# Second layer norm: per-token factors from row transfers through HBM in place of broadcast matmuls

### What does this kernel compute?

```python
def _layernorm(x, axis=-1, eps=1e-5):
    m = jnp.mean(x, axis=axis, keepdims=True)
    v = jnp.var(x, axis=axis, keepdims=True)
    return (x - m) / jnp.sqrt(v + eps)
# x: (2, 4096, 4096)
x = x + einsum('bsk,nk->bsn', _layernorm(x), weight * block_mask)
n = _layernorm(x)                                   # the second norm
logits = n @ W_router.T                             # 8 experts, top 2 of the softmax
h  = einsum('nd,erd->ner', n, A)                    # LoRA A, rank 16
out = n @ W_base.T + b_base + einsum('ner,eor->no', h * combine[:, :, None], B) * 2.0
x = x + out
```

### What was edited?

In the second norm the two matmuls for each factor against a diagonal matrix (`broadcast(1)`), the diagonals themselves and the copies of the banks are gone. Instead SyncE writes four rows of the copied sums (sum of x for two halves of the tokens, sum of squares for two halves) into a scratch in HBM, and reads each back with one transfer that repeats it on all 128 partitions. ScalarE and VectorE then compute variance, deviation, reciprocal and product for 1,024 tokens on all partitions. The turned sums and their small factors stay, for the router. The order of VectorE's and ScalarE's work changes with it. The first norm is computed as before.

```diff
+    rows = nc.dram_tensor("sum_rows", [4, 512], F32, kind="Internal").ap()
...
+        sbc = ln2f[:, 1024:3072]
+        msq = ln2f[:, 3072:4096]
...
         def prog_sync(y):
...
+            y.wait_ge(sSc, 2)
+            for i, row in enumerate((8, 40, 64, 96)):
+                y.dma_start(rows[i:i + 1, :], ssb[1][row:row + 1, :]).then_inc(sRo, 16)
+            y.wait_ge(sRo, 64)
+            for i in range(4):
+                y.dma_start(sbc[:, 512 * i:512 * (i + 1)],
+                            rows[i:i + 1, :].broadcast_to([128, 512])).then_inc(sRw[i], 16)
...
         def prog_scalar(a):
...
             deviation(1)
-            copy_halves(1)
+            a.wait_ge(sRw[0], 16)
+            a.wait_ge(sRw[1], 16)
+            a.activation(msq, sbc[:, 0:1024], AF.Square, scale=1.0 / D).then_inc(sMe, 1)
+            a.activation(nbc[:, 0:T], sbc[:, 0:1024], AF.Copy, scale=1.0 / D).then_inc(sMe, 1)
+            a.wait_ge(sV2, 1)
+            a.activation(rbc[:, 0:T], sbc[:, 1024:2048], AF.Sqrt, bias=eps[:]).then_inc(sD2, 1)
             a.wait_ge(sDf, 1)
             a.activation(rt[:, 5, :], rt[:, 4, :], AF.Exp).then_inc(sEx, 1)
...
         def prog_vector(v):
...
             v.tensor_tensor(r3(4), r3(2), over_e(mx_t), op=ALU.subtract).then_inc(sDf, 1)
+            for i in (2, 3):
+                v.wait_ge(sRw[i], 16)
+            v.wait_ge(sMe, 1)
+            v.scalar_tensor_tensor(sbc[:, 1024:2048], sbc[:, 1024:2048], 1.0 / D, msq,
+                                   op0=ALU.mult, op1=ALU.subtract).then_inc(sV2, 1)
...
             own(v.tensor_tensor(r3(8), r3(3), r3(7), op=ALU.add))
+            v.wait_ge(sD2, 1)
+            own(v.reciprocal(rbc[:, 0:T], rbc[:, 0:T]))
+            v.wait_ge(sMe, 2)
+            own(v.scalar_tensor_tensor(nbc[:, 0:T], nbc[:, 0:T], -1.0, rbc[:, 0:T], op0=ALU.mult, op1=ALU.mult))
             v.wait_ge(sEx, 1)
...
-            copy_halves(1)
             v.tensor_copy(cexp.rearrange("p (t c r) -> p t c r", c=8, r=16),
                           r3(0).unsqueeze(3).broadcast_to([128, 8, 8, 16])).then_inc(sCx, 1)
...
         def prog_tensor(t):
...
             ins.then_inc(sA, 1)
-            broadcast(1)
...
                     t.wait_ge(sAe, 1)
                     t.wait_ge(sCx, 1)
-                    t.wait_ge(sCa, 4)
-                    t.wait_ge(sCv, 4)
```

More of the change, by code:

```diff
@@ L79, in build_core_program @@
         ssb = [ln1f[:, 0:512], ln2f[:, 0:512]]
-        dg = [ln1f[:, 1024:3072], ln2f[:, 1024:3072]]
+        dg = ln1f[:, 1024:3072]
+        sbc = ln2f[:, 1024:3072]
+        msq = ln2f[:, 3072:4096]
         bp = xflat[:, 8192:8192 + D]
@@ L122, in build_core_program @@
         sAe = e(nc.semaphore("lora_a_psum_free"))
+        sRo = e(nc.semaphore("x1_sum_rows_out"))
+        sRw = [e(nc.semaphore(f"x1_sum_row{i}_spread")) for i in range(4)]
+        sMe = e(nc.semaphore("x1_mean_squares_ready"))
+        sV2 = e(nc.semaphore("x1_variance_spread_ready"))
+        sD2 = e(nc.semaphore("x1_deviation_spread_ready"))
         sDf = e(nc.semaphore("router_difference_ready"))
@@ L219, in deviation, with copy_halves @@
                 a.activation(sd_t, var_t, AF.Sqrt, bias=eps[:]).then_inc(sSd, 1)
-            def copy_halves(r):
-                a.wait_ge(sBc, 4 * r + 1)
+            def copy_halves():
+                a.wait_ge(sBc, 1)
                 a.activation(rbc[:, 0:512], pS[:], AF.Copy).then_inc(sCa, 1)
-                a.wait_ge(sBc, 4 * r + 3)
+                a.wait_ge(sBc, 3)
                 a.activation(nbc[:, 0:512], pS[:], AF.Copy).then_inc(sCa, 1)
             deviation(0)
-            copy_halves(0)
+            copy_halves()
             for n in range(NT):
@@ L283, in stats, with diagonals @@
                 own(v.reciprocal(rstd_t, sd_t))
+            def diagonals():
                 own(v.scalar_tensor_tensor(nmr_t, mean_t, -1.0, rstd_t, op0=ALU.mult, op1=ALU.mult))
-                d3 = dg[r].rearrange("p (s t c) -> p s t c", s=2, c=128)
+                d3 = dg.rearrange("p (s t c) -> p s t c", s=2, c=128)
                 idv = idf[:].unsqueeze(1).broadcast_to([128, 8, 128])
@@ L290, in stats, with copy_halves @@
                                 op=ALU.mult).then_inc(sDg, 1)
-            def copy_halves(r):
-                v.wait_ge(sBc, 4 * r + 2)
+            def copy_halves():
+                v.wait_ge(sBc, 2)
                 v.tensor_copy(rbc[:, 512:1024], pM[:]).then_inc(sCv, 1)
-                v.wait_ge(sBc, 4 * r + 4)
+                v.wait_ge(sBc, 4)
                 v.tensor_copy(nbc[:, 512:1024], pM[:]).then_inc(sCv, 1)
-                v.wait_ge(sCa, 2 * r + 2)
-                v.wait_ge(sCv, 2 * r + 2)
+                v.wait_ge(sCa, 2)
+                v.wait_ge(sCv, 2)
             def evict1(n):
@@ L330, in prog_vector @@
             stats(0)
-            copy_halves(0)
+            diagonals()
+            copy_halves()
             own(v.memset(X1[:, :, T:TC], 1.0))
@@ L441, in turn_stats, with broadcast @@
                 ins.then_inc(sLt, 1)
-            def broadcast(r):
+            def broadcast():
                 for s in range(2):
-                    t.wait_ge(sDg, 2 * r + s + 1)
+                    t.wait_ge(sDg, s + 1)
                     for h, bank in ((0, pS), (1, pM)):
                         if s == 1:
-                            t.wait_ge(sCa if h == 0 else sCv, 2 * r + 1)
-                        t.matmul(bank[:], onesf[:], dg[r][:, 1024 * s + 512 * h:1024 * s + 512 * (h + 1)],
+                            t.wait_ge(sCa if h == 0 else sCv, 1)
+                        t.matmul(bank[:], onesf[:], dg[:, 1024 * s + 512 * h:1024 * s + 512 * (h + 1)],
                                  start=True, stop=True, skip_group_check=True).then_inc(sBc, 1)
@@ L480, in prog_tensor @@
                     if n == 1 and kt == 16:
-                        broadcast(0)
+                        broadcast()
                     if n == 1 and kt == 24:
```

### Where does the old version spend its time?

One profiled execution on the slowest core, in us unless ns is written; L12 is line 12 of the kernel. 1 busy time (PEld: TensorE's weight loads), 2 busy tenths in 40 slices (PEclk: granted clock), 3 DMA queues, 4 the chain that ended last, 5 costly groups with the idle time before them and its releaser, 6 DMA issues.

```text
span 1050.8 us, 15289 instructions; the slowest of 8 cores (1047.2 to 1050.8 us)
## 1 busy us (share of the span) xinstructions
PE 976.6 (93%) x6666; PEld 629.5 (60%) x6666; DVE 436.0 (41%) x475; ACT 71.7 (7%) x73; POOL 81.8 (8%) x118
## 2 busy tenths in 40 slices
PE   0636899999999999999998999999999999999998
PEld 0213466666666666666665666666666666666665
DVE  3021865556655566656634142222222222212223
ACT  1632100000000000000001000000000000000000
POOL 6000111101011100111000000000000000000000
PEclk9978999999999999999999899999999999999999
DMA  9999699889988899888646065655556545566521
GB/s 139 171 165 169 104 173 169 148 142 156 146 145 147 139 147 146 143 145 147 102 81 111 10 123 119 121 108 94 105 116 121 112 92 104 115 121 117 90 71 44
DMA packets 36691, 129.21 MB, mean 123 GB/s; under 512 B 2704, under 2 KB 3472, under 8 KB 36624
## 3 DMA queue, kind: packets, MB, share of 16 engines
q0 software_dynamic: 31008, 111.16, 66.0%
q1 hardware_dynamic: 5616, 17.07, 4.3%
HBM read 222.59 MB, written 16.78 MB: 228 GB/s over the span
## 4 chain that ended last, share of the span: by engine, by line
PE 91%; DMA 4%; another core or an unknown queue 2%; DVE 1%; POOL 1%; issue 1%; ACTq 0%; ACT 0%; DVEq 0%; POOLq 0%
PE pslot L416 85%; DMA X<-xt_in 4%; PE pstat L430 1%; PE pslot L530 1%; PE pslot L549 1%; POOL X L175 1%; PE pmisc L449 0%; PE pstat L449 0%; DVE W L268 0%; ACTq L553 0%; PE pmisc L424 0%; PE pmisc L438 0%; DVE uu__52 L305 0%; DVE tt__51 L307 0%
## 5 line engine op out<-in xcount | busy, mean ns | idle before, releaser
L416 PE MATMUL pslot<-X,W 128*128 128x342 bf16 x6144 | 924.7, 310 | 40.5 <-DMA X<-xt_in 34.0
L416 PEld LDWEIGHTS pslot<-X,W 128*128 128x128 bf16 x6144 | 598.2, 98 | 360.3 <-issue 57.4
L389 DVE SCALAR_TENSOR_TENSOR uu__52<-nbc,pslot,X 128x1024 f32<-128x1024 f32 x31 | 40.0, 1290 | 313.3 <-PE pslot L530 313.3
L305 DVE SCALAR_TENSOR_TENSOR uu__52<-nbc,pslot,X 128x1024 f32<-128x1024 f32 x32 | 41.3, 1290 | 141.7 <-PE pslot L416 141.7
L268 DVE TENSOR_TENSOR W<-W,mb 128x4096 bf16<-128x4096 bf16 x32 | 73.4, 2294 | 9.0 <-DVE mb L265 5.4
L235 ACT ACTIVATE sq<-X 128x1024 bf16<-128x1024 bf16 x32 | 33.8, 1057 | 419.2 <-DVE X L309 419.2
L205 POOL DMA_DIRECT2D W<-w_in x32 | 22.8, 714 | 454.2 <-PE pslot L530 399.1
L253 DVE TENSOR_TENSOR MK<-MK 128x2048 bf16<-128x2048 bf16 x32 | 39.0, 1220 | 33.2 <-DMA MK<-mk_in 33.1
L167 POOL DMA_DIRECT2D MK<-mk_in x32 | 23.1, 720 | 348.5 <-DVE ms L259 347.6
L395 DVE SCALAR_TENSOR_TENSOR X<-tt__51,bias,uu__52 128x1024 f32<-128x1024 f32 x31 | 39.8, 1285 | 5.1 <-DVE tt__51 L391 4.7
L307 DVE TENSOR_TENSOR tt__51<-pslot,rbc 128x1026 f32<-128x1026 f32 x32 | 39.3, 1227 | 3.3
(11 more groups left out here) (83 smaller groups left out, 140.1 us busy)
## 6 DMA issues: line engine op xcount, KB each, us to landing
W<-w_in POOLq DMA_DIRECT2D x64, 1024.0 KB, 12.4
MK<-mk_in POOLq DMA_DIRECT2D x32, 1024.0 KB, 11.2
yt_out<-X SPq DMA_DIRECT2D x31, 512.0 KB, 8.6
X<-xt_in POOLq DMA_DIRECT2D x16, 512.0 KB, 38.5
W<-a_in POOLq DMA_DIRECT2D x1, 1024.0 KB, 9.2
X<-b_in POOLq DMA_DIRECT2D x1, 1024.0 KB, 15.9
yt_out<-X SPq DMA_DIRECT2D x2, 171.0 KB, 2.0
yt_out<-X SPq DMA_DIRECT2D x1, 170.0 KB, 2.3
```

Of the source, the lines that this page charges most:

```text
L305: own(v.scalar_tensor_tensor(uu_[:, 0:T], nbc[:, 0:T], colsum(slot), X[:, n, 0:T], op0=ALU.mult, op1=ALU.add))
L389: own(v.scalar_tensor_tensor(uu_[:, 0:T], nbc[:, 0:T], colsum(slot), X1[:, n, 0:T], op0=ALU.mult, op1=ALU.add))
L416: ins = t.matmul(piece(slot, c), lhs(i, kt), src[:, kt, PC * c:PC * (c + 1)], start=start, stop=stop, skip_group_check=True)
```

### How fast was the old version?

| what | before |
|---|---|
| time, median of 3 runs (lowest to highest) | 1057.59 us (1056.1 to 1097.88) |
| the profiled execution's own time | 1052.35 us |
| its span, slowest core (all: 1047.2 to 1050.8) | 1050.8 us |
| granted TensorE clock, mean of each core | 0.982 to 0.984 |
| TensorE matmul busy | 976.6 us, 93% |
| VectorE / ScalarE busy | 436.0 us, 41% / 71.7 us, 7% |
| L416, the matmuls of the full tiles | 6,144 records, 924.7 us |

### What was expected?

TensorE was taken to bound the kernel here; with the second tile starting between 585.5 and 589.5 against 595.8, some 5 to 10 us are gained, 6 taken, giving 1052 us, between 1046 and 1060.

### Faster or slower?

Run time went up by 0.51%.

| what | before | after |
|---|---|---|
| time, median | 1057.34 us (4 runs) | 1062.39 us (4 runs, 1061.55 to 1062.79) |
| ratio after to before, 95% interval | | 1.0051 (1.0031 to 1.007) |
| span of the profiled execution, slowest core | 1050.8 us | 1060.0 us |
| spans of all cores | 1047.2 to 1050.8 us | 1051.8 to 1060.0 us |

The kernel became 0.5% slower, about 5 us. Medians are over all executions; ratios and intervals leave out those in which one die ran at a lower clock.

What follows compares the result with a forecast made beforehand.

Steps and rivals of the forecast that it cites:

- TensorE bounds this stage: Where the change acts, TensorE works through 14.0 us tiles back to back, until the second norm's broadcast matmuls hold it.
- lets the first tile start at once: Second product's first tile could start at about 570.0 instead of 579.61 and end at 584.0 instead of 595.8.
- at most 11.8 us: Most by which the second product's first tile could end earlier without the broadcast matmuls' hold and the low clock.
- What releases the second tile: First eviction of the second norm's factors, after rows, variance, root, reciprocal, product and router; second tile starts between 585.5 and 589.5.
- the four 2 KB rows out and four 256 KB reads together take 12 us: Estimate for the sums' two trips, from SBUF at 562.6 to landing back at 574.6.
- 11 to 15 us of arithmetic: Time added after the rows land, from variance through reciprocal, router and eviction, with gaps of about 1 us.
- the strongest way to a slower kernel: Both trips queue behind loads, 15.9 us each; second tile at about 609, time 1071 us; slower by over 2%: 0.04.
- in queues that the loads keep busy: Both trips of the sums' rows go on queues kept busy by loads, which take 10.8 to 15.9 us to land.
- the reciprocal on 1,024 columns: In the second norm's factors: between 1.2 us (a fixed extra) and about 5 us (an extra by column).
- The 1 us that the forecast allowed the clock: At the second tile TensorE waits 1.5 to 5.5 us and may lose another 1 us to the clock.

### Why was the prediction wrong?

Forecast were 1052 us (1046 to 1060), a small gain; measured were 1062.39 us against 1057.34, a loss of 0.5%.

The main cause: the sums' way out to HBM and back took 22.0 us on the slowest core, because it ran among the bulk loads, and so the first eviction with the new factors came 16.5 us after TensorE wanted its bank. With the loads held until the rows had landed, and nothing else changed, the way took 9.6 us on the slowest core, TensorE waited 2.25 to 4.84 us over the cores, and the kernel took 1050.85 us, 0.6% less than before.

What held:

- TensorE bounds this stage, and taking the broadcast matmuls away lets the first tile start at once. It did: from 569.8 us on TensorE was busy 16.70 of 16.70 us where it had been busy 4.97 of 9.80. With the sums set to a constant and no transfers the kernel took 1046.61 us, so about 11 us lie on this path, as the forecast's "at most 11.8 us" said.
- What releases the second tile is the eviction with the new factors, along the order of work that was named: rows, variance, root, reciprocal, product, router, eviction. The trace shows that chain.

The step that failed is the size of one term: "the four 2 KB rows out and four 256 KB reads together take 12 us". They took 22.0 us on the slowest core; over the cores the variance started 16.6 to 24.7 us after the copy of the sums began. The estimate came near what the trips take with no loads in flight (9.6 us). The forecast's own numbers spoke against it: before, the second tile started 33.2 us after the sums lay in SBUF (562.6 to 595.8); less its 11 to 15 us of arithmetic, 18 to 22 us were left for both trips, and two trips at the 10.8 to 15.9 us that a 1 MB load took to land are 21.6 to 31.8 us. The forecast named this as the strongest way to a slower kernel, at 15.9 us for each trip, but gave it too little weight. It also had the rows wait behind loads in queues that the loads keep busy. In the trace the rows go out on SyncE's queue and the loads on GpSimd's, and the load that lengthened the way back was issued behind the first read: with that load alone held, the way back fell from 14.1 to 6.4 us and the time to 1056.70 us, level with before. By the Trainium skill, page "DMA: Bandwidth & Descriptors", section "Queues, rings and completion order", each transfer engine goes round-robin between the queues that have work, a packet at a time; this case fits that, with a later load that delays an earlier transfer by 7.7 us, but no run here tells whether the two met in the engines or in the memory.

A second term was too small as well: the reciprocal on 1,024 columns took 6.55 us, where the forecast allowed 1.2 to about 5, and all the arithmetic from the variance to the end of the eviction 15.8 us, against 11 to 15. With the reciprocal on 8 columns only, and the loads not held, the kernel took 1056.78 us, level with before. So the sign hung on either term: without 6.35 us of the reciprocal, or without the loads' share of the trips, the kernel was not slower than before. What the reciprocal took beyond the forecast's 5 us is small: as an estimate from these numbers, a reciprocal of 5 us would have left the kernel at about 1061 us. The trips are the larger: held loads gave 11.5 us, the reciprocal on 8 columns 5.6 us; with both the kernel took 1046.13 us, which is 16.3 us below the changed kernel and close to their sum of 17.1.

The account on the slowest core: before, TensorE lost 4.83 us to its longest wait, up to 5 us to the broadcast matmuls and 2.2 us to the clock in the next tile. That is up to 12 us. After, it lost 16.5 us to the wait, and the first 63 matmuls of the second tile took 10.77 us at a granted clock of 0.87, against 9.41 us before: 17.9 us. The 1 us that the forecast allowed the clock was about right.

How much the path now differs from core to core is seen in core 1, which reached the second tile 32.6 us after the copy of its sums began, sooner than any core before (33.1 to 33.9), while the others took 35.8 to 40.7 us. The old path was the same on all cores within 0.8 us; now its length hangs on the transfers of each core. Why the trips of one core were shorter than another's was not tried.

### What carries over to other kernels?

What a short transfer costs on a path that TensorE waits for was set here by the traffic beside it, issued ahead of it and behind it: 22.0 us among loads, 9.6 us without. Ask which loads are in flight at that moment, and hold those that are not needed yet until the short transfer has landed. Here the first of them to be needed, `b_in`, went out at 575.92 with the hold and was used at 603.23, 27 us later, and holding them, which was worth nothing to the old kernel (1057.39 us), turned a loss of 5 us into a gain of 6.7. Work that is spread from a few columns to all tokens on all partitions should be priced with each operation's own time by column, the reciprocal's above all.

### What did the runs show of the hardware?

- A reciprocal on VectorE, 128x1024 in f32, takes 6.55 us, where a two-operand operation of that shape takes 1.23 to 1.29 us: 6.4 ns a column. On 8 columns the difference to a copy is only 30 ns (202 against 172), so the small one hides the cost. The Trainium skill, "VectorE: DVE Perf Modes", section "First, the fixed hardware budget", says that the reciprocal is an iterated divide with a repeat count of 8; that fits this trace, where 1,024 columns cost about 5 times what a two-operand operation does.
- Four rows of 2 KB from SBUF to HBM kept their issuer waiting 6.6 us behind the last issue with two 1 MB loads issued about 7 us ahead of them, and 1.0 us with none (the loads held). What inside the transfer engines or the memory makes it so, no run here tells.
- After an idle stretch of 16.5 us (granted clock 0.59 in that window, so mostly at the lower of its two levels, 1.2 of 2.4 GHz) TensorE's next 63 matmuls took 10.77 us at a granted clock of 0.87. After waits of 0.5 to 0.6 us the same matmuls took 9.42 us, the full pace. In between the length of the wait did not settle it: with the loads held, waits of 2.71 to 4.84 us were followed by 10.53 to 11.72 us on six cores (clock 0.79 on the slowest), while waits of 2.25 and 3.80 us on the two others cost nothing (9.41 and 9.42 us). So a wait of 4 us could lose as much to the clock as one of 16.5 us.
